# A decoder layer: self attention's value products issued among a projection's, and one ring of four banks in cross attention

### What does this kernel compute?

```python
x = _layernorm(x + attn(x))         # 16 heads of 32, causal, rope; attn returns x + out
x = _layernorm(x + xattn(x, ctx))   # 16 heads of 64, keys within 128 rows
x = _layernorm(x + ffn(x))          # 2 of 8 experts a batch, 512 -> 2048 -> 512, gelu

# attn, one batch
xn = (x - mu) * rsqrt(var + eps) * ln_gamma + ln_beta
q, k, v = rope(heads(xn @ Wq + bq)), rope(heads(xn @ Wk + bk)), heads(xn @ Wv + bv)
out = (softmax(q @ k.T / sqrt(32) + causal) @ v) @ Wo + bo
# xattn, one batch
q, k, v = heads(x @ Wq), heads(ctx @ Wk), heads(ctx @ Wv)
out = (softmax(q @ k.T / 8 + window) @ v) @ Wo
```

### What does the change do?

In self attention the value products of both row tiles are one sequence of 24 matmuls; ahead of every second one stands one matmul of a projection (`nproj 1`, `nproj 2`, `nval 0`, and `val 1`, the batch's own second value tile, which moves out of the batch before). The batch's order is new, and a batch's first scores wait for the last turned queries and keys alone, not for every earlier use of the ring. In cross attention `T`, `prj`, `V`, `nx`, the value projections and `xt` share one ring of four banks; two of the four value projections move into the batch's second and third pair, `xt` to the fourth and fifth, `norm` to the second, and all of `nx` stands at the last pair. `oTh`, `oTl` get three buffers, `low_o` two. The number of matmuls is the same. Cut to its core:

```diff
-PE1 = ([("S", 0), ("nz", 0), ("nz", 1), ("pO", 0), ("pO", 1), ("nproj", 0)] + turns_of(0) + [("pot", 0), ("pot", 1)]
-       + [("S", 1), ("nproj", 1)] + outs_of(0) + [("py", 0)] + turns_of(1)
-       + [("S", 2), ("nproj", 2)] + outs_of(1) + [("py", 1)] + turns_of(2) + [("nproj", 3)]
-       + [("S", 3)] + outs_of(2) + [("nval", 0), ("nturn", 0), ("nturn", 1)] + turns_of(3) + [("nturn", 2), ("nturn", 3), ("nval", 1)])
...
+PE1 = ([("S", 0), ("pO", 0), ("val", 1), ("pO", 1), ("nz", 0), ("nz", 1)] + turns_of(0) + [("pot", 0), ("pot", 1)]
+       + [("S", 1), ("nproj", 0), ("O", 0, 0), ("nproj", 1), ("O", 1, 0)] + turns_of(1) + [("py", 0)]
+       + [("S", 2), ("O", 0, 1), ("nproj", 2), ("O", 1, 1), ("nproj", 3)] + turns_of(2) + [("py", 1)]
+       + [("S", 3), ("O", 0, 2), ("nval", 0), ("O", 1, 2)] + [("nturn", i) for i in range(4)] + turns_of(3))
...
-FIRST_PE1 = ([("nz", 0), ("nz", 1)] + [("nproj", i) for i in range(4)] + [("nval", 0), ("nval", 1)] + [("nturn", i) for i in range(4)])
+FIRST_PE1 = ([("nz", 0), ("nz", 1)] + [("nproj", i) for i in range(4)] + [("nval", 0)] + [("nturn", i) for i in range(4)])
...
+def turned_back(b):
+    order = FIRST_PE1 if isinstance(b, int) and b == 0 else PE1
+    return uses_before(b) - ring_uses(order[order.index(("nturn", 3)) + 1:])
...
+OUTS1 = [(t, j, a, low) for t in range(T) for j in range(4) for a in range(t + 1) for low in range(2)]
...
+            def dense(step, ps, n):
+                k, part = divmod(n, 3)
+                if step[0] == "py":
+                    th, tl, w = oTh[step[1]][:, k, :], oTl[step[1]][:, k, :], 3
+                else:
+                    w, t = (step[1] % 2, step[1] // 2) if step[0] == "nproj" else (2, step[1])
+                    th, tl = zh[:, k, t * P:(t + 1) * P], zl[:, k, t * P:(t + 1) * P]
+                return pe.matmul(ps[:, :], tl if part == 2 else th, (wl if part == 1 else wh)[w][:, k, :], start=n == 0, stop=n == 3 * KT - 1)
+            def values(b, ring, step, along):
+                g, batch = (step[2], b) if step[0] == "O" else (QUADS - 1, b - 1)
+                outs = [step, (step[0], 1) + step[2:]]
+                banks = [R_ps[ring.bank(st)] for st in outs]
+                if along is not None:
+                    pe.wait_ge(s["r_dve"], ring.use(along))
+                for n, (t, j, a, low) in enumerate(OUTS1):
+                    if along is not None and n % 2 == 0:
+                        last = dense(along, R_ps[ring.bank(along)], n // 2)
+                        if n // 2 == 3 * KT - 1:
+                            last.then_inc(s["r_ready"], 1)
+                    first_of_t = (j, a, low) == (0, 0, 0)
+                    if first_of_t:
+                        pe.wait_ge(s["r_dve"], ring.use(outs[t]))
+                    if n == 0:
+                        pe.wait_ge(s["r_dve"], ring.freed(("T", g, UNITS1 - 1)) if step[0] == "O" else uses_before(b) + RBANKS)
+                    if first_of_t and step[0] == "O" and g == 0:
+                        pe.wait_ge(s["v_lo"], 2 * batch + t + 1)
+                    h, block_no = 4 * g + j, BLOCKS1.index((j, t, a))
+                    to = banks[t][:, j * 2 * WIDE:(j + 1) * 2 * WIDE]
+                    if low:
+                        last = pe.matmul(to[:, 0:WIDE], pTl[g % 2][:, block_no, :], v[a][:, h, 0:WIDE], start=False, stop=a == t)
+                    else:
+                        last = pe.matmul(to[:, 0:2 * WIDE - 2], pTh[g % 2][:, block_no, :], v[a][:, h, 0:2 * WIDE - 2], start=a == 0, stop=False)
+                    if (j, a, low) == (3, t, 1):
+                        last.then_inc(s["r_ready"], 1)
...
+                along = {}
+                for n, step in enumerate(order):
+                    if step[0] in ("O", "pO") and step[1] == 0:
+                        along[step] = order[n + 1] if order[n + 1][0] != step[0] else None
                 for step in order:
                     kind = step[0]
+                    if step in along.values() or kind in ("O", "pO") and step[1] == 1:
+                        continue
+                    if kind in ("O", "pO"):
+                        values(b, ring, step, along[step])
+                        continue
...
-                            stand(pe, s["r_dve"], uses_before(b) + RBANKS, s["stood"])
+                            stand(pe, s["r_dve"], turned_back(b) + RBANKS, s["stood"])
...
 def pair_pe(m):
 
     steps = [("S", m)] if m else []
-    steps += [("prj", m + 1)] if m + 1 < PAIRS else []
-    steps += [("y", m - 3)] if m == PAIRS - 1 else []
+    steps += [("prj", m + 1)] if m + 1 < PAIRS else [("nx", 0), ("nx", 1)]
     steps += [("V", m - 1)] if m else []
-    steps += {0: [("xt", 0)], 1: [("xt", 1)], PAIRS - 2: [("nx", 0)], PAIRS - 1: [("nx", 2)]}.get(m, [])
-    steps += [("y", m - 2)] if 2 <= m and m != PAIRS - 2 else []
-    steps += {PAIRS - 1: [("nx", 3)]}.get(m, [])
-    steps += [("T", m, 0), ("T", m, 1)]
-    return steps + ([("nx", 1)] if m == PAIRS - 2 else [])
+    steps += {1: [("v", 1)], 2: [("v", 3)], 3: [("xt", 0)], 4: [("xt", 1)], PAIRS - 1: [("nx", 2), ("nx", 3)]}.get(m, [])
+    steps += [("y", m - 3)] if m >= 3 else []
+    steps += [("y", m - 2)] if m == PAIRS - 1 else []
+    return steps + [("T", m, 0), ("T", m, 1)]
 
 
 PE2 = [st for m in range(PAIRS) for st in pair_pe(m)]
-PE2 += [("nprj", 0), ("V", 7), ("nv", 0), ("y", 6), ("nv", 1), ("nv", 2), ("nS", 0), ("y", 7), ("nv", 3)]
-FIRST_PE2 = [("nx", j) for j in range(4)] + [("nprj", 0), ("nv", 0), ("nv", 1), ("nv", 2), ("nS", 0), ("nv", 3)]
-LAST_PE2 = [st for st in PE2 if st[0] not in ("nx", "nprj", "nv", "nS")] + [("lxt", 0), ("lxt", 1)]
+PE2 += [("nprj", 0), ("V", 7), ("nv", 0), ("y", 6), ("nS", 0), ("nv", 2), ("y", 7)]
+FIRST_PE2 = [("nx", j) for j in range(4)] + [("nprj", 0), ("nv", 0), ("nS", 0), ("nv", 2)]
...
+RBANKS2 = 4
+SLOTS2 = {"T": 1, "prj": 1, "nprj": 1, "V": 1, "v": 1, "nv": 1, "nx": 1, "xt": 2, "lxt": 1}
...
+class Ring2:
+    def __init__(self, b):
+        order = PE2
+        if isinstance(b, int):
+            order = {-1: FIRST_PE2, B - 1: LAST_PE2}.get(b, PE2)
+        self.base = 0 if isinstance(b, int) and b < 0 else USES_FIRST2 + USES_BODY2 * b
+        self.shift = 0 if isinstance(b, int) and b < 0 else USES_FIRST2
+        self.place, n = {}, 0
+        for st in order:
+            if st[0] in SLOTS2:
+                self.place[st] = n
+                n += SLOTS2[st[0]]
+    def bank(self, step):
+        return (self.shift + self.place[step]) % RBANKS2
+    def use(self, step):
+        return self.base + self.place[step] + 1
+    def freed(self, step):
+        return self.use(step) + SLOTS2[step[0]] - 1 + RBANKS2
...
-        S_ps, T_ps, F_ps, O_ps, Y_ps = banks("c_S", 2), banks("c_T", 2), banks("c_F", 1)[0], banks("c_O", 1)[0], banks("c_Y", 2)
+        S_ps, R_ps, Y_ps = banks("c_S", 2), banks("c_R", RBANKS2), banks("c_Y", 2)
...
                     elif kind == "V":
-                        pe.wait_ge(s["o_sum"], PAIRS * b + i + 1)
                         for j in range(2):
-                            pe.wait_ge(s["t_dve"], turned["T", i, j])
+                            pe.wait_ge(s["r_dve"], ring.freed(("T", i, j)))
...
```

More of the change, by code:

```diff
@@ new lines @@
+DVE1 = ([("S", 0), ("pO", 0), ("val", 1), ("pO", 1), ("nz", 0), ("nz", 1)] + turns_of(0) + [("pot", 0), ("pot", 1)]
+        + [("S", 1), ("nproj", 0), ("O", 0, 0), ("nproj", 1), ("O", 1, 0)] + turns_of(1) + [("nstat", 2), ("py", 0)]
+        + [("S", 2), ("O", 0, 1), ("nproj", 2), ("O", 1, 1), ("nnorm", 2), ("nproj", 3)] + turns_of(2) + [("py", 1)]
+        + [("S", 3), ("pstat",), ("O", 0, 2), ("nval", 0), ("O", 1, 2), ("pnorm",)] + [("nturn", i) for i in range(4)] + turns_of(3))
+ACT1 = ([("S", 0), ("nz", 0), ("nz", 1), ("split", 0)] + turns_of(0) + [("split", 1), ("pot", 0), ("pot", 1), ("S", 1)] + turns_of(1)
+        + [("S", 2)] + turns_of(2) + [("S", 3)] + [("nturn", i) for i in range(4)] + turns_of(3))
@@ L112 @@
 FIRST_DVE1 = [("nstat", 0), ("nnorm", 0), ("nz", 0), ("nz", 1), ("nproj", 0), ("nproj", 1), ("nproj", 2), ("nproj", 3), ("nval", 0),
-              ("nval", 1), ("nstat", 1), ("nnorm", 1)] + [("nturn", i) for i in range(4)]
+              ("nstat", 1), ("nnorm", 1)] + [("nturn", i) for i in range(4)]
 FIRST_ACT1 = [("nz", 0), ("nz", 1)] + [("nturn", i) for i in range(4)]
@@ L469, in body @@
                             act.wait_ge(s["r_ready"], ring.use(("pO", T - 1)))
-                        act.wait_ge(s["r_dve"], uses_before(b) + RBANKS)
+                        act.wait_ge(s["r_dve"], uses_before(b) + RBANKS if t == 0 else ring.freed(("val", 1)))
                         act.activation(v[t][:, :, 0:D1], vfull[t][:, :].rearrange("p (h d) -> p h d", h=HEADS), ACT.Copy).then_inc(s["v_hi"], 1)
@@ L622, in body @@
                         last.then_inc(s["r_ready"], 1)
[L623 to L638, removed]
                     elif kind == "nz":
@@ L646, in body @@
                         last.then_inc(s["r_ready"], 1)
```

(147 more changed lines are left out.)

118 lines of the change are left out of this document (54 added, 64 removed).

### What does the profiler show before the change?

One profiled execution on the slowest core, in us unless ns is written; L12 is line 12 of the kernel. 1 busy time (PEld: TensorE's weight loads), 2 busy tenths in 40 slices (PEclk: granted clock), 3 DMA queues, 4 the chain that ended last, 5 costly groups with the idle time before them and its releaser, 6 DMA issues. The chain is left out here.

```text
span 3785.9 us, 70048 instructions
## 1 busy us (share of the span) xinstructions
PE 3521.3 (93%) x24247; PEld 3102.0 (82%) x24247; DVE 1793.8 (47%) x3006; ACT 1573.5 (42%) x3695; POOL 1242.3 (33%) x1751
## 2 busy tenths in 40 slices
PE   7999999996899999899999986999999999999998
PEld 5888888885787788787888775989999888988987
DVE  5566667665455555555555554242223344243241
ACT  2444444344445555555555553242223344243241
POOL 4445545452334444433344330222111111111122
PEclk8899999997999999999999998999999999999999
DMA  2010000003100100010100003131113134133231
GB/s 80 23 33 25 25 33 33 28 22 128 40 28 33 39 28 28 28 39 33 39 28 28 28 17 130 55 138 58 53 53 138 50 140 143 67 121 138 83 111 42
DMA packets 97817, 225.76 MB, mean 60 GB/s; under 512 B 7792, under 2 KB 8048, under 8 KB 97776
## 3 DMA queue, kind: packets, MB, share of 16 engines
q1 hardware_dynamic: 83952, 174.89, 13.2%
q0 software_dynamic: 13824, 50.34, 3.7%
HBM read 165.40 MB, written 59.80 MB: 59 GB/s over the span
## 5 line engine op out<-in xcount | busy, mean ns | idle before, releaser
L48 PE MATMUL e_H<-e_xh,e_w1h 128*128 128x256 f32 x2048 | 582.9, 285 | 25.7 <-DVE e_xl L1604 13.0
L1516 ACT ACTIVATE e_hf<-e_H,e_b1cur 128x256 f32<-128x256 f32 x512 | 214.5, 471 | 905.5 <-PE e_H L50 904.9
L50 PE MATMUL e_H<-e_xh,e_w1l 128*128 128x256 f32 x2048 | 582.5, 284 | 0.0
L49 PE MATMUL e_H<-e_xl,e_w1h 128*128 128x256 f32 x2048 | 582.5, 284 | 0.0
L1579 DVE TENSOR_TENSOR e_hl<-e_hf,e_hh 128x512 fp32r<-128x512 f32 x256 | 165.7, 689 | 836.6 <-ACT e_hh L1522 836.6
L48 PEld LDWEIGHTS e_H<-e_xh,e_w1h 128*128 128x128 f32 x2048 | 395.6, 193 | 33.6 <-issue 15.9
L48 PE MATMUL e_Y<-e_w2h,e_hh 128*128 128x512 f32 x1024 | 400.4, 391 | 3.8 <-DVE e_hl L1579 3.2
L49 PE MATMUL e_Y<-e_w2l,e_hh 128*128 128x512 f32 x1024 | 400.1, 391 | 0.0
L49 PEld LDWEIGHTS e_H<-e_xl,e_w1h 128*128 128x128 f32 x2048 | 395.8, 193 | 4.6
L50 PE MATMUL e_Y<-e_w2h,e_hl 128*128 128x512 f32 x1024 | 398.5, 389 | 0.0
L50 PEld LDWEIGHTS e_H<-e_xh,e_w1l 128*128 128x128 f32 x2048 | 395.5, 193 | 0.0
(11 more groups left out here) (219 smaller groups left out, 8758.1 us busy)
## 6 DMA issues: line engine op xcount, KB each, us to landing
e_raw<-in_L_ffn_W_dram SPq DMA_DIRECT2D x64, 1024.0 KB, 7.7
e_xraw<-x2T SPq DMA_DIRECT2D x32, 512.0 KB, 3.3
e_acc<-x POOLq DMA_DIRECT2D x32, 512.0 KB, 4.2
x<-e_acc POOLq DMA_DIRECT2D x32, 512.0 KB, 3.1
out_dram<-e_res POOLq DMA_DIRECT2D x32, 512.0 KB, 3.2
a_xs<-in_x_dram SPq DMA_DIRECT2D x17, 512.0 KB, 3.5
x<-c_acc SPq DMA_DIRECT2D x17, 512.0 KB, 2.8
x2T<-c_outT SPq DMA_DIRECT2D x17, 512.0 KB, 2.9
```

What stands on the lines that cost most here:

```text
L48: pe.matmul(out, sh, mh, start=first, stop=False)
L49: pe.matmul(out, sh, ml, start=False, stop=False)
L50: return pe.matmul(out, sl, mh, start=False, stop=last)
L1516: last = act.activation(hf[j][:, a, :], H_ps[2 * (c % 2) + j][:, a * L:(a + 1) * L], ACT.Gelu, bias=b1cur[:, FT * c + 2 * j + a:FT * c + 2 ...
```

### How long did it take before?

| | |
|---|---|
| median of three runs | 3791.0 us |
| profiled execution, its time and its span | 3787.71 us, span 3785.9 us |
| TensorE busy | 3521.3 us, 93% of the span |
| VectorE, ScalarE, GpSimd busy | 47%, 42%, 33% |
| 95 to 900 us, self attention: TensorE busy, granted clock | 781.38 of 805.00 us, 0.92 |
| 914 to 2570 us, cross attention: TensorE busy, granted clock | 1473.04 of 1656.00 us, 0.97 |
| 2600 to 3786 us, experts: TensorE busy, granted clock | 1156.91 of 1186.00 us, 0.99 |
| value matmuls of self attention (lines 636 and 637) | 1,536, starting 0.11 us apart in the trace |

### What did the forecast say?

TensorE was taken to bound both attention stages, with only waits and low clock to win: 75 + 12 + 35 = 122 us, less about 17 us of new waits, leaving 105 us; 3686 us, range 3640 to 3755 us.

### What happened to the run time?

New time over old: 0.9558, so faster.

The changed kernel takes 3624.05 us (median; 3622.4 to 3627.64), against 3790.53 us for the kernel before, run beside it: a ratio of 0.9558, with an interval of 0.9541 to 0.9575. That is 166 us less. The forecast was faster, 3686 us in a range of 3640 to 3755: the side was right, and the gain is more than half as large again as forecast.

A forecast was written before the change was run, and what follows sets the result against it.

The forecast's parts named there:

- 75 us of 103 us of idle time: Cross attention: waits ahead of probability transposes, 57.4, 25.8 and 19.9 us, mostly end through four banks and reordered work; 75 us.
- New waits in the two longer rings: Both attention stages: new waits in the longer rings take back about 17 us of the 122 us gain.
- 12 us of waits: Self attention: first scores' 16.7 us wait for the values goes; 12 us counted, given seven transposing steps in a row.
- 35 us of clock: Self attention: mixing wide matmuls into narrow ones leaves few long narrow runs; some 35 us of about 55 us returns.
- the loss to the clock: Self attention: at clock 0.92, 129 us at half clock, in which wide matmuls lose about 55 us.
- The feared case: Self attention: sparse mixed runs hold the clock low, 768 wide matmuls losing some 150 us, ending at 3814 us; slower 0.07.

The follow-up runs named there:

- the ring alone: The changed kernel, but cross attention keeps its earlier order of steps, on the ring of four banks: 3679.2 us, 0.9694 of the kernel before.

### Why the gain was larger than forecast

The main cause, outright: two thirds of the gain, 109 of 160 us between the two traces, is cross attention no longer holding TensorE up ahead of the transposes of the probabilities, whose listed idle time went from 105.5 us to 0.2. Two changes did it. With the changed self attention in all four, the whole kernel took 3746.68 us with cross attention as before, 3679.2 us with its old order on four banks in one ring, 3693.48 us with its new order on the old banks, and 3624.05 us with both: 67, 53 and 123 us less. The two add up, to within a few us. (The 123 us are more than the 109 because the unchanged stage took 1339.1 us there and 1325.1 us in the trace of before.) The ring ended the waits for banks held by the next inputs and the pooled tiles; the order put work into the gap while GpSimd divides. The added buffers for the outputs stood in both runs and were never undone by themselves. The other third, 51 us in self attention, goes with TensorE's clock: 150 us at half clock in that stage before, 24 after.

- **Cross attention was to give 75 us of 103 us of idle time, and gave 109.** This is the step that failed: the idle time listed ahead of an instruction was taken for the whole cost of a wait, and the stage's busy time was put at nothing to win. Listed idle time fell by 75.7 us (118.1 to 42.4), but busy time fell by 33.2 us too (1208.13 to 1174.93), on the same 8840 matmuls. Other runs show the same: with two of the four value projections put back at a batch's end, 39.5 us more idle time came with 12.8 us more busy time at full clock; with the old order of the steps on the four banks, 26 us more idle with 29 us more busy. The rows of two transposes overlap (0.27 us long, 0.11 us apart), so a delay shorter than the overlap shows as busy time, and of a longer one only what exceeds it is listed. An estimate from the starts in the two traces: against the pace of the same pairs of instructions where nothing held them up (their fastest tenth), and outside the stretches at half clock, the transposes of the probabilities were late by 34 us beyond the listed idle time before, and by 8 us after. Some 9 of the 33 us are the clock: the stage had 32 us at half clock before and 9 after, at 0.37 us for each. That price is from the kernel with self attention alone changed: its unchanged cross attention had 38 us more at half clock than before and took 14 us longer. The Trainium skill, "Perfetto Trace Analysis", section Tensor Engine Instruction (MATMUL, LD_WEIGHTS), has the end of a TensorE row as an estimate from the instruction's size and a delay. In the same page of the Trainium skill, section Identifying the Most-Contended Engine warns that matmul busy time is no good measure of how close a kernel is to its limit. This case's trace agrees: TensorE stood at 91% busy in the stage before, and the same work then took 8% less time.
- **New waits in the two longer rings were to cost 17 us.** They cost 45 us (32.7 us in cross attention, 12.7 at the end of a batch of self attention), but the old waits that ended came to 122 us (105 and 16.7), where the forecast counted 87. In listed idle time the forecast was a gain of 75 + 12 - 17 = 70 us and the measured one 77: near, by two errors that offset each other. The missing 55 us are 7 us here, 33 us of busy time in cross attention, and 15 us of clock in self attention.
- **Self attention was to give 12 us of waits and 35 us of clock: 47 us, and it gave 51.** The sum was near by luck; the terms were not. Waits gave 1 us: the first scores' 16.7 us went, and 12.7 us in the row of seven transposing steps and some shorter ones came (idle time 25.5 to 24.3 us). Busy time gave 50 us, nearly all of the 55 that the loss to the clock was put at.
- **The clock was to come back through the mixing.** The mixing was not needed for most of it. With the new order and the value matmuls unmixed, behind the wide tile, the kernel took 3636.46 us, and the stage had kept 42 of its 51 us, at a clock of 0.95 against 0.91 before and 0.98 with the change, with 75 us at half clock against 150 and 24. The mixing on top of it gave 9 us net of the waits that come with it. That mixing can end falls of the clock is shown too: put into the old order, it left none behind any of 42 mixed runs, where the order unmixed had 39 in the stage. But there it brought a wait of 2.37 us a batch, ten long falls stood at that wait, and the stage became 40 us slower than before. What mixing would give in the old order without that wait, and which of the moves in the new order matters most, stays open: no run shows it.
- **Mixing changes nothing in the matmuls' own pace.** Right: 5.43 us for a mixed run, 5.46 us for its parts apart. Here the first narrow matmul behind a wide one starts its successor 0.03 us later, where narrow ones alone start 0.11 us apart, and the wide one behind a narrow one takes 0.32 us instead of 0.23 (510.18 to 510.50 us in the trace after), so what one saves the next pays. The Trainium skill, "TensorE: Matmul & The Clock Gate", section Step-by-step: what each phase is for, has the next weight load run while the present matmul runs. This case's trace agrees: the load for the narrow matmul that starts at 510.50 us starts at 510.26 us, under the wide one of 510.18 us.
- **The feared case, mixed runs that stay at half clock, exists.** A kernel slower than before had 0.07 of the chances. With the value matmuls mixed in the old order of self attention, a group of one wide and two narrow matmuls takes 0.86 us at half clock against 0.45 at full, and the whole kernel took 3720.68 us, still less than before since cross attention was changed. With the change's order the clock's records show no fall between the first and the last batches.

### What carries over to other kernels?

The idle time listed ahead of TensorE's instructions is a lower bound on what a wait costs when rows overlap: compare starts of the same work in a disturbed and an undisturbed place, and price a wait by that. Work moved into a gap needs a bank there (with the new order on two banks, 43 us of waits stood ahead of the same transposes), and a free bank without work moves the wait to the next engine (with the ring alone, the wait for GpSimd grew from 25.8 to 49.2 us). Before matmuls are mixed to keep the clock up, try the order around the runs first, and look for the wait that a mix can bring: here the new order kept four fifths of the stage's gain with no mixing, and mixing in the old order made it slower.

### What did the runs show of the hardware?

Three things stand out. The clock fell without idle time: before the change, falls in self attention came behind runs of 24 narrow value matmuls (825.3 to 827.9 us: TensorE busy 2.60 of 2.60 us at full clock; the next 4.40 us, all busy, at 0.61). A mixed run of wide and narrow matmuls that began at half clock did not leave it: 0.50 over 13.7 us with 13.46 us busy, while a run of wide matmuls alone was back at full clock within 4.4 us. And the same idle gap does not always bring a fall: of fifteen waits of 2.6 us in the unchanged cross attention, five had one in the trace of before and twelve in that of the kernel with self attention alone changed, and the same work took 1325.1 us and 1339.1 us. Two executions do not show whether that is due to the stage ahead: the kernel before varied by as much by itself, from 3787.71 us to 3803.73 us.
